# Handing over slot by slot between four engines in a graph-convolution kernel

### What is the reference?

```python
B, C, N, T = (8, 128, 512, 64)
xw = jnp.einsum('bcnt,dc->bdnt', x, W_w) + W_b[None, :, None, None]
h = jnp.transpose(xw, (0, 3, 2, 1)).sum(axis=1)
...  # adj_w from h, memory, cw, cwa; softmax; mask of the largest 80% of a row
adj = adj_w * mask
xh = jnp.einsum('bcnt,bnm->bcmt', xw, adj)
xh = jnp.einsum('bcnt,cd->bdnt', xh, theta)
out = jnp.einsum('bcnt,dc->bdnt', xh, conv_w) + conv_b[None, :, None, None]
return out * emb + skip
```

### What does the change do?

All counts of `node_done`, `yh_ready`, `yl_ready`, `mix_done` and `scaled_ready` go from one for a pair to one for a slot. `split_y` on ScalarE, `split_y` and `scale_out` on VectorE become two instructions of 128x512 each in place of one of 128x1024; the waits of TensorE and GpSimd are for the slot that they use. Buffers, matmuls, the order of the steps and GpSimd's instructions stay.

```diff
 def node(g, s):
-                if s == 0 and g >= YP:
-                    pe.wait_ge(yl_ready, g - YP + 1)
+                if g >= YP:
+                    pe.wait_ge(yl_ready, 2 * (g - YP) + s + 1)
...
-                if s == 1:
-                    last.then_inc(node_done, 1)
+                last.then_inc(node_done, 1)
...
 def channel_mix(g):
-                pe.wait_ge(yl_ready, g + 1)
-                if g >= 1:
-                    pe.wait_ge(scaled_ready, g)
                 for s in range(2):
+                    pe.wait_ge(yl_ready, 2 * g + s + 1)
+                    if g >= 1:
+                        pe.wait_ge(scaled_ready, 2 * (g - 1) + s + 1)
...
-                last.then_inc(mix_done, 1)
+                    last.then_inc(mix_done, 1)
...
 def split_y(g):   # ScalarE
-                act.wait_ge(node_done, g + 1)
-                if g >= YB:
-                    act.wait_ge(mix_done, g - YB + 1)
-                nc.scalar.copy(y_hi[:, g % YB, :, :], ps_y[g % YP][:, :, :]).then_inc(yh_ready, 1)
+                for s in range(2):
+                    act.wait_ge(node_done, 2 * g + s + 1)
+                    if g >= YB:
+                        act.wait_ge(mix_done, 2 * (g - YB) + s + 1)
+                    nc.scalar.copy(y_hi[:, g % YB, s, :], ps_y[g % YP][:, s, :]).then_inc(yh_ready, 1)
...
 def add_skip(g):   # GpSimd
-                pool.wait_ge(scaled_ready, g + 1)
                 for s in range(2):
+                    pool.wait_ge(scaled_ready, 2 * g + s + 1)
...
 def split_y(g):   # VectorE
-                dve.wait_ge(yh_ready, g + 1)
-                V.tensor_tensor(y_lo[:, g % YB, :, :], ps_y[g % YP][:, :, :], y_hi[:, g % YB, :, :], ALU.subtract).then_inc(yl_ready, 1)
+                for s in range(2):
+                    dve.wait_ge(yh_ready, 2 * g + s + 1)
+                    V.tensor_tensor(y_lo[:, g % YB, s, :], ps_y[g % YP][:, s, :], y_hi[:, g % YB, s, :], ALU.subtract).then_inc(yl_ready, 1)
...
 def scale_out(g):   # VectorE
-                dve.wait_ge(mix_done, g + 1)
...
-                V.tensor_tensor(o_sb[:, g % OB, :, :], ps_out[:, :, :], emb_sb[:, None, :].to_broadcast([P, 2, N]), ALU.mult).then_inc(scaled_ready, 1)
+                for s in range(2):
+                    dve.wait_ge(mix_done, 2 * g + s + 1)
+                    V.tensor_tensor(o_sb[:, g % OB, s, :], ps_out[:, s, :], emb_sb[:, :], ALU.mult).then_inc(scaled_ready, 1)
```

More of the change, by code:

```diff
@@ L443, in high_adj @@
                 if a >= 2:
-                    act.wait_ge(node_done, PAIRS * (a - 1))
+                    act.wait_ge(node_done, 2 * PAIRS * (a - 1))
                 act.wait_ge(masked, a * NT + i + 1)
@@ L472, in split_x @@
                     if g >= XS:
-                        act.wait_ge(node_done, g - XS + 1)
+                        act.wait_ge(node_done, 2 * (g - XS + 1))
                     nc.scalar.copy(xt_hi[:, g % XS, :, :, :], xt_in[:, g % XT, :, :, :]).then_inc(xh_ready, 1)
```

### What did one profiled run look like?

How to read it: one execution, slowest core, us unless ns; L and a number is a source line. 1 busy time by engine, 2 the same in 40 slices (tenths; PEclk the granted TensorE clock), 3 DMA queues, 4 the chain that set the end, 5 groups by cost and what they waited for, 6 DMA issues and landing times.

```text
span 2046.8 us, 23949 instructions
## 1 busy us (share of the span) xinstructions
PE 1913.4 (93%) x8196; PEld 1544.8 (75%) x8196; DVE 1689.4 (83%) x2427; ACT 935.5 (46%) x1120; POOL 1569.1 (77%) x1316
## 2 busy tenths in 40 slices
PE   0959989999999999999999999999999999999997
PEld 0427867787887877878787878878778888888885
DVE  7796999999979998899979999799989787643333
ACT  0314534544454454545455554544546454444442
POOL 0105878888888788888888888887888898888886
PEclk9979989999999999999999999999999999999999
DMA  9847989799998999899998999899997889989997
GB/s 359 291 166 211 307 262 272 202 308 293 325 267 226 327 301 319 219 277 305 314 298 212 324 291 324 240 250 320 307 266 198 227 211 241 233 220 231 233 233 171
DMA packets 150073, 541.35 MB, mean 264 GB/s; under 512 B 17089, under 2 KB 17601, under 8 KB 149953
## 3 DMA queue, kind: packets, MB, share of 16 engines
q1 hardware_dynamic: 113088, 405.59, 56.9%
q0 software_dynamic: 36864, 134.23, 34.6%
HBM read 405.54 MB, written 134.22 MB: 264 GB/s over the span
## 4 chain that ended last, share of the span: by engine, by line
PE 58%; DVE 36%; issue 3%; DMA 2%; POOL 0%; ACT 0%; POOLq 0%; SPq 0%; DVEq 0%; ACTq 0%
PE ps_y L337 14%; PE ps_y L338 14%; PE ps_y L339 14%; DVE low L621 5%; DVE o_sb L683 5%; DVE xs L568 5%; DVE rest L630 5%; DVE y_lo L677 4%; PE ps_out L362 4%; PE ps_out L364 4%; PE ps_out L363 4%; DVE work L600 3%; DVE adj_lo L638 3%; DMA stage<-x_time_dram 2%; DVE prob L634 2%
## 5 line engine op out<-in xcount | busy, mean ns | idle before, releaser
L530 POOL TENSOR_TENSOR o_sb<-o_sb,x_nat 128x512 f32<-128x512 f32 x512 | 667.8, 1339 | 300.9 <-DVE o_sb L683 226.2
L337 PE MATMUL ps_y<-adj_hi,xt_hi 128*128 128x512 f32 x2048 | 804.1, 393 | 35.3 <-DVE adj_lo L638 35.3
L338 PE MATMUL ps_y<-adj_lo,xt_hi 128*128 128x512 f32 x2048 | 799.7, 390 | 0.0
L339 PE MATMUL ps_y<-adj_hi,xt_lo 128*128 128x512 f32 x2048 | 799.2, 390 | 0.0
L520 POOL TENSOR_TENSOR xt_lo<-xt_in,xt_hi 128x512 fp32r<-128x512 f32 x512 | 679.1, 1362 | 69.2 <-ACT xt_hi L474 69.1
L683 DVE TENSOR_TENSOR o_sb<-ps_out,emb_sb 128x1024 f32<-128x1024 f32 x256 | 311.8, 1218 | 304.1 <-PE ps_out L364 304.1
L486 ACT CAST y_hi<-ps_y 128x1024 fp32r<-128x1024 f32 x256 | 258.9, 1011 | 527.9 <-PE ps_y L339 527.9
L337 PEld LDWEIGHTS ps_y<-adj_hi,xt_hi 128*128 128x128 f32 x2048 | 386.5, 189 | 120.6 <-DVE adj_lo L638 38.5
L338 PEld LDWEIGHTS ps_y<-adj_lo,xt_hi 128*128 128x128 f32 x2048 | 386.4, 189 | 81.4 <-issue 1.4
L339 PEld LDWEIGHTS ps_y<-adj_hi,xt_lo 128*128 128x128 f32 x2048 | 386.2, 189 | 80.9
L480 ACT COPY x_nat<-bias_e 128x1024 f32<-128x1024 f32 x256 | 269.3, 1052 | 122.1 <-POOL o_sb L530 76.6
(11 more groups left out here) (89 smaller groups left out, 1119.1 us busy)
## 6 DMA issues: line engine op xcount, KB each, us to landing
xt_in<-xt_dram SPq DMA_DIRECT2D x256, 512.0 KB, 4.5
x_nat<-x_dram POOLq DMA_DIRECT2D x256, 512.0 KB, 7.8
out_dram<-o_sb SPq DMA_DIRECT2D x256, 512.0 KB, 4.9
stage<-x_time_dram SPq DMA_DIRECT2D x224, 512.0 KB, 8.4
stage<-x_dram SPq DMA_DIRECT2D x32, 512.0 KB, 4.5
cw_sb<-cw_dram SPq DMA_DIRECT2D x1, 1024.0 KB, 7.7
cwa_sb<-cwa_dram SPq DMA_DIRECT2D x1, 1024.0 KB, 10.0
memT_sb<-mem_t_dram SPq DMA_DIRECT2D x1, 256.0 KB, 5.7
```

Source lines behind the costliest of these rows:

```text
L337: nc.tensor.matmul(o, xt_hi[:, g % XS, s, i, :], hi, start=i == 0, stop=False)
L338: nc.tensor.matmul(o, xt_hi[:, g % XS, s, i, :], lo, start=False, stop=False)
L339: last = nc.tensor.matmul(o, xt_lo[:, g % XS, s, i, :], hi, start=False, stop=i == NT - 1)
L530: nc.gpsimd.tensor_tensor(o_sb[:, g % OB, s, :], o_sb[:, g % OB, s, :], x_nat[:, g % XN, s, :], ALU.add).then_inc(row_done, 1)
```

### How long did it take before?

| | |
|---|---|
| time, median of 3 runs | 2046.61 us |
| profiled execution: its time, its span | 2048.64 us, 2046.8 us |
| TensorE matmul busy | 1913.4 us, 93%, 8196 instructions |
| VectorE busy | 1689.4 us, 83%, 2427 instructions |
| GpSimd busy | 1569.1 us, 77%, 1316 instructions |
| ScalarE busy | 935.5 us, 46%, 1120 instructions |
| mean granted TensorE clock | 0.984 |
| chain that ended last | TensorE 58%, VectorE 36% of the span |

### What was expected?

The prediction took TensorE as nearly full (234.58 of 240 us busy), VectorE close behind (221.02 us). Minus 14, minus at most 14, plus 25 us came near zero: no change at 2047 us, range 2030 to 2066 us.

### Did it help?

About level: a run takes 0.48% less time than it did.

With the change the kernel takes 2040.64 us (median of 10 runs, 2037.49 to 2045.07); the kernel before, run beside it, takes 2051.88 us (10 runs, 2045.06 to 2058.38). The ratio is 0.9952, with a 95% interval of 0.994 to 0.9963: about 10 us faster by the ratio, small but clear of the noise. The profiled execution took 2040.88 us, its span is 2039.1 us (before 2048.64 and 2046.8 us), so the two profiles differ by less than the medians, 7.7 us.

The account below looks back on a forecast made before the run.

Parts of the forecast that it names:

- the price on VectorE: VectorE's instructions cut in two: at least 0.14 us more each, 0.28 us a step, about 25 us back in all.
- the 85 to 90: Loop steps, of some 220, forecast to lie on VectorE's chain and so to pay for the cut instructions.
- the same sum: Minus 14 us, minus at most 14 us, plus 25 us for VectorE's longer work: near zero.
- the stalls before a mix: TensorE's channel mix waits for the scaling to empty its output banks: 23 times, 29.9 us in all, the most winnable there.
- The leg from VectorE back to TensorE: Mix starts at the scaling's first half: up to 0.6 us off each of 23 stalls, about 14 us.
- the leg from TensorE to VectorE: Scaling starts at the mix's first half, ending about 0.6 us sooner; TensorE gains in at most 23 stretches, up to 14 us.
- ScalarE's added instructions: ScalarE's extra instructions were to fall into its waits of 463.4 us and cost nothing.

### Why the forecast of no change was wrong

**The main cause.** The kernel became 0.48% faster because VectorE starts to scale a mix when its first half is done, and because GpSimd then starts to add the input when the first half is scaled. With this hand-over alone by slots the kernel took 0.9933 of the time before. With VectorE's early start taken back from that, it took 0.9985; with GpSimd's early start taken back from the whole change, 0.9978 in place of 0.9952. The time comes out where one batch turns to the next: TensorE waits there for a tile of the low part of the new adjacency, 10.7 us over six turns before and 2.1 us after. It came out in spite of a price on VectorE of 0.5%.

**The step that failed: the price on VectorE.** The prediction took 0.28 us a step and about 25 us in all, from the mean lengths of the records: 679 to 743 ns for 512 elements, twice, against 1218 ns for 1,024. The records of neighbouring instructions overlap. From start to start one instruction of 1,024 took 1.13 us and two of 512 took 1.19 to 1.20 us, so a step, with its scaling and its `y_lo`, pays 0.13 us. With the instructions cut in two and nothing handed over earlier the kernel took 2062.88 us, 0.5% or 10.3 us more than before by the ratio. What went wrong is thus the price of one step; 10.3 us at 0.13 us are some 80 steps, near the 85 to 90 that the prediction counted. With 10 in place of 25 the same sum would have come out faster, by 4 to 18 us. The Trainium skill, Perfetto Trace Analysis, Optimizing Scalar/DVE Operations, says that part of a profiled instruction's length overlaps with the next one, and puts VectorE's overhead at about 60 ns on SBUF and 125 ns on PSUM; the traces agree on the overlap, and here show about 0.06 us for each further instruction, though one input is in PSUM; the measurement decides.

**The gain: about the right size, at another place.** The prediction looked for 14 us, and at most 14 more, in the stalls before a mix, where TensorE waits for the scaling to empty its output banks. Price and result together say that the earlier hand-overs are worth 20 us. But those stalls stayed (32.7 us in the loop before, 33.9 after): the earlier starts there only paid for the added work, which alone had raised them to 39.2 us. What remained came mostly from the turn of the batch, which the sum did not hold at all, although the trace had the wait, 1.8 us at a turn on average. From the profile with the instructions only cut in two to that of the whole change, the turns give 9.7 us, the stalls 5.3 us, and TensorE's busy time is 5.5 us shorter (1916.6 against 1911.1). That the sum of the gains was about right was therefore luck in part. The leg from VectorE back to TensorE (a mix starts when the first half of the scaling is done), up to 14 us in the prediction, is worth about 4.5 us (0.9955 without it, 0.9933 with it, with intervals that just meet); the leg from TensorE to VectorE (the scaling starts when the first half of the mix is done), up to 14 us as well, about 10.7 us (0.9985 against 0.9933).

**What the sum left out: GpSimd.** The prediction did not count GpSimd's earlier start. VectorE's instructions with two inputs in SBUF can be held up by GpSimd's additions and subtractions: one that can take 0.74 us lay 5.71 us, until GpSimd's run of four instructions was over, and in the three traces compared it ended 0.55 to 0.56 us after that run. The low part of the adjacency lay behind such a run as well, and TensorE went on 0.61 us after the run's end both before and after the change. So near the end of a batch VectorE's path goes through GpSimd, and GpSimd's waits for the scaling. With GpSimd alone back at pairs the wait at the turns was 9.3 us in place of 2.1. The Trainium skill, SBUF — State Buffer, Who interferes with whom, has the rule that a VectorE instruction with two SBUF inputs contends with GpSimd's reads and that the later one blocks until the first finishes; by that rule the traces agree that it blocks, but they show it blocked at times through a whole run of GpSimd instructions, and there the measurement decides. No run took one of the two inputs out of SBUF, so that this lock is the carrier is read from the traces and not shown by itself.

**What held.** ScalarE's added instructions cost nothing that shows: `y_hi` and `y_lo` by slots alone gave 1.0007 (0.9995 to 1.0019). TensorE had never waited for `y_lo`, so nothing was to be won there; the added instructions cost at most 0.2%.

### What carries over to other kernels?

Cut an instruction in two where an engine waits for its first half, not along the whole chain: here only the scaling paid (0.9933 alone, 0.9952 with the node result cut as well; the intervals of these two overlap, and the node result alone gave 1.0007). Take the price of a cut from the pitch of starts, not from the lengths of records. When an engine that shares a path with another starts earlier, follow the other one too: its run may be what holds the first engine at the next hand-over.

### What did the runs show of the hardware?

A VectorE instruction with two SBUF inputs waited not for one GpSimd instruction but for an unbroken run of four, 5.71 us instead of 0.74. It is not always so: a few us later two others (the masking, `prob` from `rest` and `prob`) got through between GpSimd's instructions in 3.31 us, and GpSimd's two subtractions beside them took 3.46 us instead of 2.55. What decides between the two is not shown. Instructions with one input in PSUM ran at their usual length beside the same GpSimd work (1.21 to 1.22 us for 1,024 elements). Two VectorE instructions of 512 elements whose records are 0.68 to 0.69 us long start 0.60 us apart.
